# Graph attention edge stage: scores three items ahead, copies one step behind, sums two and three steps behind, larger rings

### Which function is being tuned?

```python
f_src = feat @ W_src.T + b_src;  f_dst = feat @ W_dst.T + b_dst;  f_v = feat @ W_v.T + b_v
a = f_src[src] + f_dst[dst]
e = jnp.where(a >= 0, a, 0.2 * a)
ex = exp(e - segment_max(e, dst)[dst]);  sa = ex / segment_sum(ex, dst)[dst]
rst = segment_sum(f_v[src] * sa, dst)        # x = x + rst
```

### Which lines change?

TensorE asks for scores three items ahead (it was two) and sums two steps behind (it was one). ScalarE copies turned weights and one-hots one step behind (it was the same step), and takes absolute marks five ahead (it was four). VectorE weighs one step behind, rescales and adds three behind, and makes one-hots four ahead (they were zero, two and three). The ring of one-hots grows from four to eight, those of copied one-hots and weighted values from two to four, and the PSUM tile of turned one-hots from one to two. The copied one-hots and the weighted values now lie in `H`, the array of normalised nodes, which nothing else uses in this stage.

```diff
-                oht = sb("l0_oht", [P, R, IT], BF16, st)
+                oht = sb("l0_oht", [P, U, IT], BF16, st)
...
-                oh_e = sb("l0_ohe", [P, 2, TJ, P], F32, st)
-                we_t = sb("l0_we", [P, 2, TJ, 2 * C], F32, st)
+                spare = H[:, :, :].rearrange("p n c -> p (n c)")
+                oh_e = spare[:, 0:R * IT].rearrange("p (k j n) -> p k j n", j=TJ, n=P)
+                we_t = spare[:, R * IT:3 * R * IT].rearrange("p (k j c) -> p k j c", j=TJ, c=2 * C)
...
-                OH = ps("l0_OH", [P, TJ, P], F32, st)
+                OH = [ps(f"l0_OH{k}", [P, TJ, P], F32, st) for k in range(2)]
...
# TensorE: turn
-                            if after(i, 1):
-                                pe.wait_ge(ohe_ready, i)
+                            if after(i, 2):
+                                pe.wait_ge(ohe_ready, i - 1)
...
                         def step(lap, u):
-                            front(lap, u, 2)
+                            front(lap, u, 3)
+                            collect(lap, u, -2)
                             turn(lap, u, 0)
-                            collect(lap, u, -1)
...
# ScalarE: onehots and weights
-                            if after(i, 2):
-                                act.wait_ge(accp_ready, i - 1)
-                            nc.scalar.activation(oh_e[:, b, :, :], OH[:, :, :], ACT.Copy).then_inc(ohe_ready, 1)
+                            if after(i, R):
+                                act.wait_ge(accp_ready, i - R + 1)
+                            nc.scalar.activation(oh_e[:, g, :, :], OH[b][:, :, :], ACT.Copy).then_inc(ohe_ready, 1)
...
-                            if after(i, 2):
-                                act.wait_ge(accp_ready, i - 1)
-                            nc.scalar.activation(we_t[:, b, :, 0:C], W[b][:, :, :], ACT.Copy).then_inc(we_ready, 1)
+                            if after(i, R):
+                                act.wait_ge(accp_ready, i - R + 1)
+                            nc.scalar.activation(we_t[:, g, :, 0:C], W[b][:, :, :], ACT.Copy).then_inc(we_ready, 1)
...
                         def step(lap, u):
+                            weights(lap, u, -1)
                             exps(lap, u, 0)
+                            onehots(lap, u, -1)
                             bring(lap, u, 2)
-                            weights(lap, u, 0)
-                            onehots(lap, u, 0)
-                            whose(lap, u, 4)
+                            whose(lap, u, 5)
...
# VectorE: onehot and weigh
-                            if after(i, R):
-                                dve.wait_ge(a_ready, i - R + 1)
-                                dve.wait_ge(oh_ready, i - R + 1)
-                                dve.wait_ge(rest_ready, i - R + 1)
+                            if after(i, U):
+                                dve.wait_ge(a_ready, i - U + 1)
+                                dve.wait_ge(oh_ready, i - U + 1)
+                                dve.wait_ge(rest_ready, i - U + 1)
...
-                            if after(i, 2):
-                                dve.wait_ge(accp_ready, i - 1)
-                            nc.vector.tensor_tensor(we_t[:, b, :, C:2 * C], we_t[:, b, :, 0:C], G[:, s, :, C:2 * C],
+                            if after(i, R):
+                                dve.wait_ge(accp_ready, i - R + 1)
+                            nc.vector.tensor_tensor(we_t[:, g, :, C:2 * C], we_t[:, g, :, 0:C], G[:, s, :, C:2 * C],
                                                     ALU.mult).then_inc(wv_ready, 1)
...
                         def step(lap, u):
                             leaky(lap, u, 1)
-                            mine = scale(lap, u, -2)
+                            mine = scale(lap, u, -3)
                             running(lap, u, 1)
-                            add(lap, u, -2, mine)
+                            add(lap, u, -3, mine)
                             back(lap, u, 1)
-                            weigh(lap, u, 0)
+                            weigh(lap, u, -1)
                             gap(lap, u, 1)
-                            onehot(lap, u, 3)
+                            onehot(lap, u, 4)
```

More of the change, by code:

```diff
@@ L598, in layer0_edges @@
                 w_t = sb("l0_w", [P, R, IT + 2], F32, st)
-                oh_e = sb("l0_ohe", [P, 2, TJ, P], F32, st)
-                we_t = sb("l0_we", [P, 2, TJ, 2 * C], F32, st)
+                spare = H[:, :, :].rearrange("p n c -> p (n c)")
+                oh_e = spare[:, 0:R * IT].rearrange("p (k j n) -> p k j n", j=TJ, n=P)
+                we_t = spare[:, R * IT:3 * R * IT].rearrange("p (k j c) -> p k j c", j=TJ, c=2 * C)
+                assert 3 * R * IT <= NBT * C
                 rest_of = sb("l0_rest_of", [P, R], F32, st)
@@ L676, in front @@
                             b = s % 2
-                            g, gl = ring(s, lp)
                             pe.wait_ge(gat[s], 16 * TJ * (lp + 1))
@@ L688, in front @@
                             for k in range(3):
-                                last = nc.tensor.matmul(A[b][:, :], fd_t[:, s, k * C:(k + 1) * C], oht[:, g, :],
+                                last = nc.tensor.matmul(A[b][:, :], fd_t[:, s, k * C:(k + 1) * C], oht[:, s, :],
                                                         start=False, stop=(k == 2), skip_group_check=True)
@@ L699, in turn @@
                             g, _ = ring(s, lp)
-                            ov = oht[:, g, :].rearrange("p (j e) -> p j e", j=TJ)
+                            ov = oht[:, s, :].rearrange("p (j e) -> p j e", j=TJ)
                             wv = w_t[:, g, 0:IT].rearrange("p (j e) -> p j e", j=TJ)
-                            if after(i, 1):
-                                pe.wait_ge(ohe_ready, i)
+                            if after(i, 2):
+                                pe.wait_ge(ohe_ready, i - 1)
                             for j in range(TJ):
-                                last = nc.tensor.matmul(OH[:, j, :], ov[:, j, :], ident_b[:, :],
+                                last = nc.tensor.matmul(OH[b][:, j, :], ov[:, j, :], ident_b[:, :],
                                                         start=(j == 0), stop=(j == TJ - 1), skip_group_check=True)
@@ L729, in collect @@
                             for j in range(TJ):
-                                last = nc.tensor.matmul(accp[b][:, 0:2 * C], oh_e[:, b, j, :], we_t[:, b, j, :],
+                                last = nc.tensor.matmul(accp[b][:, 0:2 * C], oh_e[:, g, j, :], we_t[:, g, j, :],
                                                         start=(j == 0), stop=(j == TJ - 1), skip_group_check=True)
@@ L776, in onehots @@
                             act.wait_ge(oh_ready, i + 1)
-                            if after(i, 2):
-                                act.wait_ge(accp_ready, i - 1)
-                            nc.scalar.activation(oh_e[:, b, :, :], OH[:, :, :], ACT.Copy).then_inc(ohe_ready, 1)
+                            if after(i, R):
+                                act.wait_ge(accp_ready, i - R + 1)
+                            nc.scalar.activation(oh_e[:, g, :, :], OH[b][:, :, :], ACT.Copy).then_inc(ohe_ready, 1)
                             if after(i, R):
                                 act.wait_ge(acc_scaled, i - R + 1)
-                            nc.scalar.activation(rest_of[:, g:g + 1], oht[:, g, 0:1], ACT.Copy, scale=-1.0,
+                            nc.scalar.activation(rest_of[:, g:g + 1], oht[:, s, 0:1], ACT.Copy, scale=-1.0,
                                                  bias=1.0).then_inc(rest_ready, 1)
                         def weights(lap, u, d):
-                            i, s, _ = item(lap, u, d)
+                            i, s, lp = item(lap, u, d)
                             if not exists(i, NI):
@@ L789, in weights @@
                             b = s % 2
+                            g, _ = ring(s, lp)
                             act.wait_ge(wt_ready, i + 1)
-                            if after(i, 2):
-                                act.wait_ge(accp_ready, i - 1)
-                            nc.scalar.activation(we_t[:, b, :, 0:C], W[b][:, :, :], ACT.Copy).then_inc(we_ready, 1)
+                            if after(i, R):
+                                act.wait_ge(accp_ready, i - R + 1)
+                            nc.scalar.activation(we_t[:, g, :, 0:C], W[b][:, :, :], ACT.Copy).then_inc(we_ready, 1)
                         def step(lap, u):
+                            weights(lap, u, -1)
                             exps(lap, u, 0)
+                            onehots(lap, u, -1)
                             bring(lap, u, 2)
-                            weights(lap, u, 0)
-                            onehots(lap, u, 0)
-                            whose(lap, u, 4)
+                            whose(lap, u, 5)
                         run_items(act, step)
@@ L813, in onehot @@
                                 return
```

(19 more changed lines are left out.)

### What did one profiled run look like?

The page is one execution under the profiler, slowest core; times in us unless marked ns, Lnnn a source line. Parts: engine busy times, 40 slices in busy tenths (PEclk is TensorE's granted clock), DMA queues, the critical chain, the costliest instruction groups (busy, mean ns, idle before and its releaser), DMA issues. The chain is left out here.

```text
span 4219.2 us, 78804 instructions
## 1 busy us (share of the span) xinstructions
PE 3007.6 (71%) x16644; PEld 1914.6 (45%) x16868; DVE 2930.7 (69%) x5753; ACT 1728.7 (41%) x3040; POOL 2078.7 (49%) x2274
## 2 busy tenths in 40 slices
PE   0005677777777777714699999999999999366664
PEld 0002555555555555511355555555555555255552
DVE  6568999999999999998344444444444444677776
ACT  0421555555555555511355555555555555200001
POOL 0002777777777777701466666666666666000001
PEclk9558999999999999968899999999999999699997
DMA  1853544444444444402566666667666666155551
GB/s 31 314 200 123 147 139 140 136 140 138 139 141 138 138 140 140 132 10 93 162 204 199 199 200 199 198 200 199 199 199 200 199 199 193 46 149 147 147 145 52
DMA packets 440626, 655.46 MB, mean 155 GB/s; under 512 B 81381, under 2 KB 294943, under 8 KB 440578
## 3 DMA queue, kind: packets, MB, share of 16 engines
q1 hardware_dynamic: 305410, 319.26, 26.0%
q0 software_dynamic: 98304, 268.57, 22.4%
q10 hardware_dynamic: 36864, 67.13, 4.3%
HBM read 530.01 MB, written 124.50 MB: 155 GB/s over the span
## 5 line engine op out<-in xcount | busy, mean ns | idle before, releaser
L1059 POOL DMA_INDIRECT l_G<-rows_d,l_sidx x1024 | 968.2, 946 | 595.0 <-ACT l_h L1198 291.4
L662 POOL DMA_INDIRECT l_G<-rows_d,l_sidx x1024 | 1042.4, 1018 | 331.2 <-issue 305.1
L1289 DVE TENSOR_TENSOR l_msg<-l_G,l_ST 128x512 f32<-128x512 f32 x256 | 176.0, 688 | 548.3 <-issue 401.7
L1198 ACT ACTIVATE l_h<-l_H,l_cols 128x512 f32<-128x512 f32 x512 | 352.1, 688 | 464.8 <-PE l_H L1105 367.6
L730 PE MATMUL l_accp<-l_we,l_ohe 128*128 128x256 f32 x2048 | 493.5, 385 | 0.0
L1397 PE MATMUL ag_accp<-ag_msg,ag_pick 128*128 128x128 f32 x2048 | 307.0, 297 | 213.0 <-DVE ag_pick L1441 208.5
L686 PE MATMUL l_A<-ident,l_G 128*128 128x128 f32 x1024 | 172.6, 293 | 399.6 <-DVE l_oht L820 337.6
L730 PEld LDWEIGHTS l_accp<-l_we,l_ohe 128*128 128x128 f32 x2048 | 377.0, 194 | 42.1
L1397 PEld LDWEIGHTS ag_accp<-ag_msg,ag_pick 128*128 128x128 f32 x2048 | 260.6, 200 | 259.5 <-DVE ag_pick L1441 157.9
L1277 DVE TENSOR_SCALAR big<-l_SC,l_cols 128x512 f32<-128x512 f32 x256 | 192.1, 751 | 238.7 <-PE l_SC L1120 237.7
L686 PEld LDWEIGHTS l_A<-ident,l_G 128*128 128x128 f32 x1024 | 111.2, 144 | 501.0 <-DVE l_oht L820 246.8
(11 more groups left out here) (187 smaller groups left out, 6140.4 us busy)
## 6 DMA issues: line engine op xcount, KB each, us to landing
msg_d<-l_msg ACTq DMA_DIRECT2D x256, 256.0 KB, 2.9
ag_msg<-msg_d SPq DMA_DIRECT2D x256, 256.0 KB, 2.6
l_G<-rows_d,l_sidx POOLq DMA_INDIRECT x2048, 3.2
l_lo<-mark_d SPq DMA_DIRECT2D x256, 128.0 KB, 3.0
l_lo<-code_d SPq DMA_DIRECT2D x256, 128.0 KB
l_fd<-dst_d SPq DMA_DIRECT2D x256, 96.0 KB, 3.4
l_pd<-dst_d SPq DMA_DIRECT2D x256, 96.0 KB
l_ea<-ea_d SPq DMA_DIRECT2D x256, 96.0 KB
```

The costliest lines, as they stand in the source:

```text
L662: nc.gpsimd.indirect_dma_start(out=G[:, s, j, :], out_offset=None, in_=rows_d[0][:, :], in_offset=bass.IndirectOffsetOnAxis(ap=sidx[:, hal ...
L1059: nc.gpsimd.indirect_dma_start(out=G[:, s, j, :], out_offset=None, in_=rows_d[1][:, :], in_offset=bass.IndirectOffsetOnAxis(ap=sidx[:, hal ...
L1198: nc.scalar.activation(out_t[:, s % 2, :], in_p[:, :], ACT.Silu, bias=cols[:, col:col + 1]).then_inc(ready, 1)
```

### What were the times without the change?

| what | value |
|---|---|
| median of three runs | 4217.08 us (4215.15 to 4220.59) |
| profiled execution, its own time | 4221.1 us |
| its span | 4219.2 us |
| VectorE busy, 700 to 1400 us | 671.87 us of 700 |
| GpSimd busy, 700 to 1400 us | 532.98 us of 700 |
| TensorE busy, 700 to 1400 us | 502.66 us of 700 |
| ScalarE busy, 700 to 1400 us | 377.16 us of 700 |
| TensorE granted clock, 700 to 1400 us | 0.97 |

### What happened to the run time?

About level: a run takes 0.36% more time than it did.

The changed kernel took 4230.69 us (median of 9, 4224.01 to 4234.88) against 4216.56 us for the kernel before in the same comparison (median of 9, 4212.44 to 4220.59): ratio 1.0036, 95% interval 1.0025 to 1.0046, so 14 us slower by the medians. The profiled execution took 4231.6 us, with a span of 4229.8 us.

The account below looks back on a forecast made before the run. The prediction took GpSimd's gathers to bound the first edge stage, so the change saves nothing and adds only a longer drain: 4217 + 4 = 4221 us, range 4195 to 4240 us.

Parts of the forecast that it names:

- within 0.2%: Whole kernel: the time stays within 0.2% of the kernel before; chance 0.57.
- the one given 0.23: Whole kernel: the changed kernel is slower by over 0.2%; chance 0.23.
- the gathers set the pace: First edge stage: GpSimd's 1024 gathers bound it, 1373.6 us with idle time, so freeing TensorE, ScalarE and VectorE gains nothing.
- VectorE's own limit: First edge stage: if gathers got shorter, VectorE's 5.20 us step would limit, saving 0.2 us times 256, about 4170 us.
- its 5.37 us an item: First edge stage: GpSimd's pace, 1373.6 us of gathers and idle time before them over 256 items.
- The longer drain: End of first edge stage: last sums one step later and TensorE held by the last gather add 4 us.
- a shifted order: First edge stage: the new order may free gather time spent beside VectorE, giving about 4170 us; faster by over 0.2%: 0.2.
- a worse overlap: First edge stage: the shifted order could instead lengthen gathers beside VectorE, said to cost as easily; no size or own chance.

### Why was the prediction right about the bound and short on the loss?

The prediction was 4221 us, in 4195 to 4240, with "within 0.2%" as the likeliest. The time, 4230.69 us, is in the range, but 14 us above the kernel before (ratio 1.0036): the likeliest case did not come, the one given 0.23 did.

**The cause in short.** Two losses show in the traces. The later sums move VectorE's stalls to a place behind which a gather begins beside VectorE's first scan and takes 1.5 to 1.95 us in place of about 1; GpSimd, which is the limit, needs 5 to 13 us more from its first gather to its last (1386.1 and 1386.5 us before, 1391.4 and 1398.8 us after). The scores three ahead lengthen the end of the stage behind the last gather by 6.2 us. A stall here is a VectorE step of over 5.5 us, where an undisturbed one takes 5.20 us.

**What held: the gathers set the pace, so the freed engines gain nothing.** GpSimd is taken up from the first gather to the last in both kernels, and with one of four gathers left out the kernel before took 4173.08 us and VectorE was busy 700.00 of 700 us. The prediction put VectorE's own limit at about 4170 us, from 0.2 us times 256 off 4217 us. The changed kernel with the same gathers left out took 4174.61 us: there was nothing for a deeper look-ahead to win on VectorE's side either. In the full kernel the stalls moved from in front of the weighing to in front of the rescaling, 13 of them in 700 us where there were nine. One reading of the prediction is a mean and hides how the two engines run: its 5.37 us an item. In an undisturbed step the four gathers and their gaps of 0.30 us take 5.20 us as well, VectorE's own step; 156 of the 255 intervals from item to item in the kernel before are within 0.04 us of that. Of the 56 us by which the 255 exceed it, 30 stand at the 31 index copies: there GpSimd falls behind by about 1 us each time.

**The longer drain was right in kind and too small.** The drain is the time from the start of the last gather to the end of VectorE's last addition. The prediction took 4 us, for sums a step later and TensorE held back by the last gather. It measured 6.2 us, in two traces of each kernel (21.1 and 20.7 us before, 27.1 and 27.1 us after). It belongs to the scores three ahead: with them two ahead the changed kernel drained in 20.8 us, though its sums are as late, and the kernel before with only the look-ahead added drained in 25.4 us. TensorE's queue runs in order, so while it waits for the last item's rows it also holds back the sums and turns behind that wait, now those of one item more; one whole VectorE step (1809.37 to 1814.31, 4.9 us) is added behind the last gather.

**The step that failed: a worse overlap of gathers and VectorE was given no term.** The prediction said that a shifted order might let part of the gathers' time go, and that "the reverse, a worse overlap, costs as easily"; its sum has nothing for it. It cost 5 us in the traced execution of 4231.6 us, which is near the median, and 12 to 13 us in the one of 4241.0 us, which is slower than all eleven others; which of the two losses is the larger at the median is not shown. It comes with the later copies and sums, with or without the look-ahead: two more kernels that have them took 1391.6 and 1397.2 us from first gather to last, two that lack them 1387.1 and 1386.5 us. The buffers that come with them (rings of four in `H`, a second PSUM tile) were not run apart from them. In time, the changed kernel with no look-ahead at all took 4233.93 us, ratio 1.0037 (1.0023 to 1.0051).

**How.** In undisturbed steps the four gathers keep to fixed places beside VectorE's work and take 1.03, 1.07, 0.95 and 0.95 us. Without later sums VectorE stalls in front of the weighing; with them mostly in front of the rescaling, which its first scan follows, and the next gather often begins inside that scan. Such gathers took 1.50 to 1.95 us. Leaving out one near 440 us, where the stage starts and which every trace has, there are none over 1.5 us in the four traces without later sums, and 9, 14, 10 and 17 in the four with them (scores two ahead, no look-ahead, the changed kernel and its second trace). Their time above 1.02 us each, the mean gather, comes to 5.8, 9.4, 5.9 and 12.1 us; the run from first gather to last was 5.3, 10.9, 5.1 and 12.5 us longer than the 1386.3 us before. As GpSimd is the limit, every such microsecond lengthens the stage. The number of stalled steps rises too, from 15 or 16 to between 22 and 31, but by itself that shows no cause: VectorE's step is fixed, so a longer run of gathers must bring more stall time. Why later sums also make stalls shorter and more frequent was not isolated.

**The sum.** By the means of two traces each: first gather 2.2 us earlier after than before (it lies ahead of the changed code and differs among traces of one kernel by up to 2.3 us), gathers' run +8.8 us, drain +6.2 us, the rest of the kernel behind the stage +2.9 us, together 15.7 us, by which the mean spans differ. With the first trace of the changed kernel alone it is -2.8, +5.1, +6.2 and +2.5 us, together 11 us. The medians differ by 14 us; both traced executions of the kernel before (4221.1 and 4220.1 us) are some 4 us above its median of 4216.56 us. So these are sizes of terms in traces and not a split of the 14 us. The 3 us behind the stage, in code that is the same, stay open.

**What stays open besides.** The parts do not add: look-ahead alone cost 12.4 us by the medians, of which its trace shows 4.5 us in the drain and nothing in the gathers' run; later sums alone cost 16.6 us, both 14.1 us. The larger ring with earlier one-hots alone cost 5.1 us (ratio 1.0006 to 1.0024) where its trace shows under 2 us more in gathers' run and drain together. Its VectorE does take 0.12 us more once per loop turn, as in every kernel with the larger ring that was looked at, but whether that reaches the end here is not shown.

**Rivals.** That the gathers only look full and the chain of the other engines sets the pace is out: with a quarter of them gone, 44 us went. That DMA traffic makes them long has the numbers against it: in the second edge stage a gather took 946 ns while the core moved 199 GB/s, in the first 1018 ns at 139 GB/s. That the change slowed the work of a step is out as the main cause: undisturbed steps stay at 5.20 us, and without the gathers' limit the two kernels differ by 1.5 us, not 14. That the short tensor_scalar at line 864 lengthens the gathers beside it is out as well: made in another form, the gathers took 1042.2 us where they took 1042.4, and the kernel 4220.9 us. The Trainium skill, page "SBUF — State Buffer", section "Who interferes with whom", names `tensor_scalar` among the VectorE operations that can hold the port pair shared with GpSimd; this run does not show that for the one at line 864. The same section says that a VectorE instruction with two SBUF inputs contends with a GpSimd instruction that reads SBUF. By that rule the index copies suffer, and the trace is in line with it, though it does not single out which VectorE instruction does it: 0.21 us for the first, ahead of VectorE's steps, and 455 ns on average in the stage, 514 ns in the changed kernel.

### What carries over to other kernels?

Ask first whether the engine with no waits but issue is already full from the first to the last item: deeper look-ahead among the others then only moves their stalls, and must be paid for in the drain. Here one item further ahead in TensorE's in-order queue put one more VectorE step behind the last gather, 4.9 of 6.2 us. If the full engine's operations take longer beside some work of another engine, count what the new order does to that overlap as a term of the sum with its own size, not as noise of both signs: ask where the other engine will stall, and what of it runs beside the full engine when it starts again. And take a second trace before reading a difference of 5 us from one.

### What did the runs show of the hardware that was not expected?

Gathers and VectorE fall into a common rhythm: in undisturbed steps the four gathers begin at the same four places of VectorE's 5.20 us step. Where a gather begins in that step is what its time goes by: in all traces of these kernels one that began 0.1 to 0.55 us behind the start of the first running-maximum scan took 1.49 to 1.92 us, some sixty cases, and ended 2.02 to 2.05 us behind that start. With three gathers an item they stand at other places, and each takes longer: GpSimd's timeline of the kernel before with three gathers,

```profile
999.58 1.60 POOL L662 DMA_INDIRECT l_G<-rows_d,l_sidx  x1 [0.63 <-issue]
1001.49 1.21 POOL L662 DMA_INDIRECT l_G<-rows_d,l_sidx  x1 [0.31 <-issue]
1003.01 1.15 POOL L662 DMA_INDIRECT l_G<-rows_d,l_sidx  x1 [0.30 <-issue]
```

so 768 gathers were busy 981.1 us (1277 ns each) where 1024 took 1042.4 us (1018 ns each), while VectorE's 5.20 us step stayed the same. A gather's time in a trace is therefore no price that can be multiplied by a number of gathers.

TensorE's granted clock fell during a long wait: in the changed kernel TensorE stood for 3.95 us until 983.92 us, the granted clock was 0.50 (1.2 GHz) from 982.2 to 988.9 us and back at 1.00 (2.4 GHz) from 991.2 us, and the eight sum matmuls behind that wait took 3.23 us, 1.89 us one step later. Between stalls VectorE's step stayed 5.20 us. Where the stalls were gone the granted clock was 1.00 over 700 us, against 0.97 and 0.95.

```profile
983.92 1.11 PE L687 MATMUL l_A<-ident,l_G 128*128 128x128 f32 x4 [3.95 <-DMA l_G<-rows_d,l_sidx]
...
986.32 3.23 PE L731 MATMUL l_accp<-H 128*128 128x256 f32 x8
...
991.25 1.89 PE L731 MATMUL l_accp<-H 128*128 128x256 f32 x8
```
